# All four score strips of an attention step issued together in layer 1, and a second result buffer in the first expert round

### What does this kernel compute?

```python
x = x + xattn0(layernorm(x), ctx)              # attention "layer 0"
x = x + moe0(layernorm(x))                     # 16 experts, top 2, plus a shared expert
x = x + xattn1(layernorm(x), ctx)              # attention "layer 1"
x = x + block(layernorm(x))                    # causal attention "layer 2", then 8 experts, top 2

def xattn1(q, k, v):                           # per sequence
    qh, kh, vh = split_heads(q @ w_q.T + b_q), split_heads(k @ w_k.T + b_k), split_heads(v @ w_v.T + b_v)
    attn = softmax(qh @ kh.T / sqrt(16))
    return merge_heads(attn @ vh) @ w_o.T + b_o
```

### What does the change do?

In layer 1 every engine but GpSimd gets a step of its own (full_step). TensorE issues all four groups' scores at once, strip beside strip, as soon as the first half of the spread keys is there. VectorE takes the four maxima ahead of the copies of the probabilities, with the additions of the expert outputs, the statistics and the moments between and behind them. ScalarE runs the four exponentials in a row. The keys are handed from ScalarE to GpSimd in two halves instead of one. In the first expert round the second block's result goes to a buffer of its own, so that its bias addition no longer waits for the first block's scatter; the first two experts' biases are copied later.

```diff
+        y_buf = set0[0][:, 0:2, :]
+
+        def out_of(k):
+
+            return y_buf if isinstance(k, int) and k == 1 else ysb
...
             def spread_keys(t, p):
-                pool.wait_ge(s_Ke, t + 1)
                 wait(pool, s_S, NG * (t - 1))
                 for c in range(DC):
+                    pool.wait_ge(s_Ke, DC * t + c + 1)
...
-            def keys_out(layer, t, p):
+            def keys_out(layer, t, p, outputs=0):
                 act.wait_ge(s_K, t + 1)
                 wait(act, s_Kbd, DC * (t - 1))
+                wait(act, s_res, outputs)
                 for c in range(DC):
-                    i = act.activation(Kt[p][:, c, :], ps_B[:, P * c:P * c + P], ACT.Identity,
-                                       bias=vec[:, 4 * layer + 2 + c:4 * layer + 3 + c])
-                i.then_inc(s_Ke, 1)
+                    act.activation(Kt[p][:, c, :], ps_B[:, P * c:P * c + P], ACT.Identity,
+                                       bias=vec[:, 4 * layer + 2 + c:4 * layer + 3 + c]).then_inc(s_Ke, 1)
...
+            def full_step(b, p, before, following):
+                t, q = NB + b, 1 - p
+                second = neighbour(1, b, 2)
+                if before:
+                    reciprocals_out(t - 1, q)
+                for g in range(NG):
+                    exponents(t, g, p)
+                keys_out(following, t + 1, q, t if before else 0)
+                queries_out(following, t + 1, q)
+                tokens_out(second, t + 2, p)
...
-                dve.wait_ge(s_first_i, 1)
-                for i in range(NR):
-                    biases(first_expert(dve, i), i)
...
+            def full_step(b, p, k):
+                t, q = NB + b, 1 - p
+                before, before2, before3 = (neighbour(1, b, -i) for i in range(1, 4))
+                second = neighbour(1, b, 2)
+                x, bx = stream[second], at(b, 2)
+                if before is not None:
+                    probs_out(t - 1, 3)
+                    reciprocals(t - 1, q)
+                    repeat_reciprocals(t - 1, q)
+                maxima(t, 0)
+                maxima(t, 1)
+                if before is not None:
+                    heads_out(t - 1, q)
+                if second == 1:
+                    add_outputs(b + 2, p, k)
+                    dve.wait_ge(s_com, b + 3)
+                if second == 2:
+                    dve.wait_ge(s_xl, NB + bx + 1)
+                maxima(t, 2)
+                stats_of(x, bx, p)
+                dve.wait_ge(s_st, t + 3)
+                maxima(t, 3)
+                moments_of(p)
+                if before2 is not None:
+                    x2, bx2 = stream[before2], at(b, -2)
+                    dve.wait_ge(s_res, t - 1)
+                probs_out(t, 0)
+                if before2 is not None:
+                    dve.bn_stats(stats2[p][:, :], x2[:, bx2, :]).then_inc(s_st2, 1)
+                if before is not None:
+                    residual(stream[before], t - 1, at(b, -1))
+                if before2 is not None:
+                    dve.wait_ge(s_st2, t - 1)
+                probs_out(t, 1)
+                if before2 is not None:
+                    dve.bn_aggr(mv2[p][:, :], stats2[p][:, :]).then_inc(s_mv2, 1)
+                normalise(x, t + 2, bx, p)
+                values_out(neighbour(1, b, 1), t + 1, q)
+                probs_out(t, 2)
...
+                if layer == 2:
+                    dve.wait_ge(s_first_i, 1)
+                    for i in range(NR):
+                        biases(first_expert(dve, i), i)
...
-                wait(dve, s_sum, 32 * k + 16 if not isinstance(k, int) or k else 0)
-                dve.tensor_tensor(ysb[:, :, :], ps_y[:, :].rearrange("p (h d) -> p h d", h=2),
+                wait(dve, s_sum, 0 if isinstance(k, int) else 32 * k + 16)
+                dve.tensor_tensor(out_of(k)[:, :, :], ps_y[:, :].rearrange("p (h d) -> p h d", h=2),
...
+            def all_scores(t, p):
+                pe.wait_ge(s_Qe, t + 1)
+                wait(pe, s_PT, NG * t)
+                for c in range(DC):
+                    pe.wait_ge(s_Kbd, DC * t + c + 1)
+                    for g in range(NG):
+                        rows = slice(RG * g, RG * g + RG)
+                        i = pe.matmul(ps_S[g][:, BT * c:BT * c + BT], Qt[p][rows, c, :],
+                                      Kbd[p][rows, c, :, :].rearrange("p h k -> p (h k)"),
+                                      start=(c == 0), stop=True, skip_group_check=True)
+                        if c == DC - 1:
+                            i.then_inc(s_S, 1)
...
+            def full_step(b, p, k):
+                t, q = NB + b, 1 - p
+                before, following, second = (neighbour(1, b, i) for i in (-1, 1, 2))
+                all_scores(t, p)
+                if before is not None:
+                    spread_reciprocals(t - 1, q, t + 1, 0)
+                    weigh_values(t - 1, 1, q)
+                keys(following, t + 1, q, t - 1 if before is not None else NB)
+                queries(following, t + 1, q)
+                turn_probs(t, 0)
+                if before is not None:
+                    output(before, t - 1, q, 0)
+                turn_probs(t, 1)
+                values(following, t + 1, q, t if before is not None else NB)
+                turn_probs(t, 2)
+                weigh_values(t, 0, p)
+                turn_probs(t, 3)
+                tokens(second, t + 2, p, k)
```

More of the change, by code:

```diff
@@ L834, in add_block @@
                     for h in range(2):
-                        pool.indirect_dma_start(out_rows[:, :], row_of(tok_i[:, h:h + 1]), ysb[:, h, :], None,
+                        pool.indirect_dma_start(out_rows[:, :], row_of(tok_i[:, h:h + 1]), out_of(k)[:, h, :], None,
                                                 bounds_check=NT - 1, oob_is_err=False,
@@ L988, in step @@
                     for_ffn = layer != 1 and neighbour(layer, b, -4) == layer
-                    if before:
+                    if layer == 1:
+                        full_step(b, p, before, following)
+                        return
+                    after_full = layer == 2 and isinstance(b, int) and b == 0
+                    if before and not after_full:
                         exponents(t - 1, 3, q)
-                    if following is not None:
+                    if following is not None and not after_full:
                         tokens_out(following, t + 1, q)
@@ L1017, in attention @@
                         weight_out(3)
+                    else:
+                        tokens_out(layer, t0 + 1, 1)
                 for b in range(FIRST):
@@ L1453, in step @@
                     following, second = (neighbour(layer, b, i) for i in range(1, 3))
+                    if layer == 1:
+                        full_step(b, p, k)
+                        return
+                    after_full = layer == 2 and isinstance(b, int) and b == 0
                     if second is not None:
                         x, bx = stream[second], at(b, 2)
-                        if second == 1:
-                            add_outputs(b + 2, p, k)
-                            dve.wait_ge(s_com, b + 3)
                         if second == 2 and isinstance(b, int):
-                            dve.wait_ge(s_xl, NB + bx + 1 if layer == 1 or b < 3 else 2 * NB)
+                            dve.wait_ge(s_xl, NB + bx + 1 if b < 3 else 2 * NB)
                     if before2 is not None:
                         x2, bx2 = stream[before2], at(b, -2)
-                        residual(x2, t - 2, bx2)
+                        if not after_full:
+                            residual(x2, t - 2, bx2)
                     if second is not None:
@@ L1467, in step @@
                         dve.wait_ge(s_st, t + 3)
-                    if before is not None:
+                    if before is not None and not after_full:
                         probs_out(t - 1, 2)
@@ L1681, in weigh @@
                 for h in range(2):
-                    i = dve.tensor_scalar(ysb[:, h, :], ysb[:, h, :],
+                    i = dve.tensor_scalar(out_of(k)[:, h, :], out_of(k)[:, h, :],
                                           meta[:, bass.ds(k, 1), h, bass.ds(e, 1)].rearrange("p o w -> p (o w)"), None, ALU.mult)
@@ L1742, in keys @@
                 pe.wait_ge(s_xTe, t + 1)
-                wait(pe, s_Ke, t)
+                wait(pe, s_Ke, DC * t)
                 wait(pe, s_res, outputs)
@@ L1818, in output @@
                 pe.wait_ge(s_On, t + 1)
-                pe.wait_ge(s_Ke, keys_done)
+                wait(pe, s_Ke, DC * keys_done)
                 for c in range(DC):
@@ L1918, in step @@
                     for_ffn = layer != 1 and neighbour(layer, b, -4) == layer
-                    if before is not None:
+                    if layer == 1:
+                        full_step(b, p, b // 2 + 1 if isinstance(b, int) else k + 1 - p)
+                        return
```

(6 more changed lines are left out.)

### What does the profiler show before the change?

How to read it: one execution, slowest core, us unless ns; L and a number is a source line. 1 busy time by engine, 2 the same in 40 slices (tenths; PEclk the granted TensorE clock), 3 DMA queues, 4 the chain that set the end, 5 groups by cost and what they waited for, 6 DMA issues and landing times.

```text
span 999.0 us, 22894 instructions
## 1 busy us (share of the span) xinstructions
PE 922.0 (92%) x6745; PEld 734.6 (74%) x6746; DVE 557.8 (56%) x1441; ACT 545.2 (55%) x2235; POOL 436.8 (44%) x816
## 2 busy tenths in 40 slices
PE   6999999797899899999999999997969999999994
PEld 5787877555776577777777777765858888888884
DVE  3787888774443688888877787888401011110111
ACT  4787876511222477677777888765423333333332
POOL 4343434561441457677544333356534422422232
PEclk9999999888999999999999999988989999999998
DMA  6721230154874111111000000029776521542211
GB/s 195 204 75 56 77 126 24 65 197 141 256 239 137 43 39 43 39 37 37 2 2 7 12 17 11 11 68 340 194 227 207 129 41 34 130 122 29 43 34 28
DMA packets 76258, 92.84 MB, mean 93 GB/s; under 512 B 12932, under 2 KB 67532, under 8 KB 76172
## 3 DMA queue, kind: packets, MB, share of 16 engines
q1 hardware_dynamic: 51888, 49.36, 16.3%
q0 software_dynamic: 15968, 34.51, 13.1%
q10 hardware_dynamic: 8316, 7.91, 2.5%
HBM read 55.85 MB, written 37.20 MB: 93 GB/s over the span
## 4 chain that ended last, share of the span: by engine, by line
PE 70%; DVE 7%; ACT 7%; POOL 5%; issue 5%; DMA 3%; POOLq 0%; SPq 0%; ACTq 0%; DVEq 0%
PE bank L1898 12%; PE bank L1907 11%; PE bank L1777 6%; PE bank L1791 6%; ACT Pr L935 5%; PE bank L1821 4%; PE bank L1754 4%; PE bank L1762 4%; PE bank L1805 4%; POOL xg_d L785 3%; PE bank L2050 2%; PE bank L1747 2%; PE bank L2080 2%; PE bank L1893 2%; PE bank L2084 2%
## 5 line engine op out<-in xcount | busy, mean ns | idle before, releaser
L935 ACT ACTIVATE Pr<-bank,negm 128x128 f32<-128x128 f32 x768 | 274.1, 385 | 44.1 <-DVE negm L1137 39.5
L935 ACT ACTIVATION_READ_ACCUMULATOR Pr<-bank,negm 128x1 f32 x768 | 171.9, 224 | 0.0
L1675 DVE TENSOR_TENSOR room<-bank,b_cur 128x512 f32<-128x512 f32 x21 | 14.5, 692 | 235.9 <-PE bank L1907 200.8
L1137 DVE TENSOR_REDUCE negm<-bank 128x4 f32<-128x512 f32 x192 | 131.0, 684 | 25.8 <-PE bank L1777 12.6
L1144 DVE COPY PT<-bank 128x512 f32<-128x512 f32 x192 | 130.3, 679 | 17.0 <-PE bank L1791 9.8
L1791 PE MATMUL bank<-ident,Pr 128*128 128x128 f32 x768 | 116.1, 280 | 10.5 <-ACT Pr L935 10.4
L1777 PE MATMUL bank<-room,Qt 32*128 32x256 f32 x768 | 109.3, 402 | 4.2 <-DVE PT L1144 4.2
L1791 PEld LDWEIGHTS bank<-ident,Pr 128*128 128x128 f32 x768 | 90.3, 143 | 28.9 <-ACT Pr L935 16.9
L637 POOL TENSOR_TENSOR note<-eps 128x1 f32<-128x1 f32 x93 | 19.5, 210 | 186.0 <-DVE room L1682 115.1
L978 ACT ACTIVATE PT<-bank,b_cur 128x256 f32<-128x256 f32 (+1 forms) x84 | 37.6, 448 | 96.7 <-PE bank L1898 96.6
L1898 PE MATMUL bank<-room,w 128*128 128x256 f32 (+1 forms) x352 | 81.8, 362 | 3.1 <-ACT room L971 1.6
(11 more groups left out here) (308 smaller groups left out, 1867.8 us busy)
## 6 DMA issues: line engine op xcount, KB each, us to landing
yg_d<-zeros SPq DMA_DIRECT2D x32, 256.0 KB, 2.5
w<-in_L_ffn_e_w SPq DMA_DIRECT2D x8, 1024.0 KB, 10.0
w<-in_L_ffn_e_w POOLq DMA_DIRECT2D x6, 1024.0 KB, 7.5
XL<-xg_d SPq DMA_DIRECT2D x23, 256.0 KB, 3.5
room<-xg_d SPq DMA_DIRECT2D x22, 265.0 KB, 2.9
yg_d<-XL ACTq DMA_DIRECT2D x22, 256.0 KB, 3.3
ctx<-in_ctx SPq DMA_DIRECT2D x32, 128.0 KB, 2.1
XL<-in_L_ffn_e_w POOLq DMA_DIRECT2D x4, 1024.0 KB, 7.9
```

The costliest lines, as they stand in the source:

```text
L935: i = act.activation(Pr[g % 2][:, j, :], ps_S[g][:, P * j:P * j + P], ACT.Exp, bias=negm[g][:, j:j + 1], accum_out=sums[p][:, h:h + 1])
L1137: dve.tensor_reduce(negm[g][:, :], ps_S[g][:, :].rearrange("p (h k) -> p h k", h=HG), AX_X, ALU.max, negate=True).then_inc(s_max, 1)
```

### What were the times without the change?

| what | before |
|---|---|
| median of three runs | 1000.86 us (1000.1 to 1004.85) |
| profiled execution: its own time / span | 1000.89 us / 999.0 us |
| TensorE (PE) busy | 922.0 us, 92% |
| VectorE (DVE) busy | 557.8 us, 56% |
| ScalarE (ACT) busy | 545.2 us, 55% |
| GpSimd (POOL) busy | 436.8 us, 44% |
| 390 to 410 us, inside layer 1: PE / DVE / ACT / POOL busy | 19.38 / 17.18 / 14.92 / 14.08 us of 20 |
| same stretch: granted clock | 1.00 |

### Did it help?

New time over old: 1.0273, so slower.

| what | before | after |
|---|---|---|
| median | 1000.48 us (998.32 to 1004.85, 4 runs) | 1029.6 us (1028.24 to 1031.87, 4 runs) |
| ratio after / before | | 1.0273, 95% interval 1.024 to 1.0305 |
| profiled execution: its own time / span | 1000.89 / 999.0 us | 1028.24 / 1026.6 us |
| span up to the first scores of layer 1 | 339.75 us | 337.94 us |
| layer 1 (first scores to the first scores of layer 2) | 165.25 us | 198.74 us |

The kernel became 2.7% slower. Layer 1 lost 33.5 us; everything behind it won 4.1 us. The 1.8 us ahead of layer 1 are not told apart from the change from run to run: in three traces of kernels with the old code there, the first scores of layer 1 came at 338.81, 339.75 and 342.47 us.

What follows compares the result with a forecast made beforehand. The prediction took a closed loop through GpSimd, TensorE and VectorE to bound layer 1 at 12.6 us a step: +25 us there, less 3 us in the first expert round, net +22 us, so 1023 us, range 1004 to 1040.

Steps and rivals of the forecast that it cites:

- a loop: Layer 1: late moments, GpSimd's chain, spread keys, scores and maxima wait on each other; 12.6 us per step instead of 10.2 to 10.3.
- The count of steps: Layer 1: ten full steps lose 23 us, three others lose about 3, three win about 1; sum +25 us.
- the ten full steps: Layer 1 steps with both the gathers and the second normalisation; forecast to lose 23 us together.
- three early ones: Layer 1 steps without the second normalisation; forecast to lose about 3 us together.
- three late ones: Layer 1 steps without gathers; forecast to win about 1 us together.
- the size of the loop: Layer 1: 7.35 us on GpSimd, about 0.5 us last scores, some 4.8 us VectorE and handovers; 12.6 us.
- a fall of TensorE's granted clock: Layer 1, in the new gaps: would lengthen the loop further; no size given.
- the forecast (25 us): Layer 1: summed loss of +25 us over its steps, before the first expert round's gain.
- The other case of the forecast: Layer 1: overlooked slack, VectorE's work sets steps of about 9.9 us, kernel near 991 us; faster given 0.13.
- the joint issue: Layer 1 on TensorE: eight score matmuls in one go, two runs of 1.13 us becoming one of perhaps 1.5 us.
- the second buffer: First expert round: removes TensorE's 5.44 us wait, but the third block meets the single buffer again; 3 us counted.

### Why was the prediction right on the direction and the cause, and where its sizes missed?

**The main cause was named and is shown.** The kernel became slower because VectorE now takes the moments of sequence t+2 behind all four maxima of sequence t. The forecast said that this closes a loop: moments, GpSimd's chain, spread keys, scores, maxima, moments. Each half of that has its run. With the moments moved ahead of the maxima again (the additions and the reciprocals with them) and everything else of the change kept, the kernel took 991.4 us instead of 1029.6. With nothing but the late statistics and moments put into the kernel before, it took 1041.19 us against 1001.24. Layer 1 went from 165.25 to 198.74 us with the change, to 157.6 with the moments early, and to 203.9 with the late moments alone. The loop closes through GpSimd's queue: the root that waits for the moments stands in it ahead of the spread that the scores wait for, with two gathers, the output bias and the second normalisation between them, 7.38 us in the kernel after and 7.35 before. No run changed GpSimd's order, so whether an earlier spread would open the loop too is not shown.

**The count of steps held.** The forecast let the ten full steps lose 23 us, three early ones without the second normalisation lose about 3, and three late ones without gathers win about 1. In the kernel after, the first three lost 2.4 us (33.9 together against 31.5 before), the last three won 0.8 (29.4 against 30.2), and the ten full ones lost 31.8 (135.4 against 103.6). So the miss lies in the full steps.

**The step that missed is the size of the loop in the real run.** The forecast put the loop at 12.6 us: 7.35 us on GpSimd, 0.5 us for the last scores, 4.8 us on VectorE. It named a fall of TensorE's granted clock as something that would lengthen the loop, but left it out of the sum. It fell: in six of the ten full steps the scores ran at 0.50 to 0.61, and these steps took 13.9 to 14.2 us, the other four 12.55 to 12.94. In one step at the low clock the handover from the spread keys to the first maxima measured 1.59 us, as the scores took 2.09 us, and VectorE's part 5.28 us, 0.41 us of it a wait for a product of TensorE. With filler products ahead of the scores, which held the clock at 1.00, the three terms measured 7.39, 0.78 and 4.78 us in one step, and the full steps 12.52 to 12.96 us. So GpSimd's and VectorE's terms were right at the full clock, and the 0.5 us for the last scores were too little at either. The fillers took the ten full steps from 135.4 to 128.2 us, so the clock is worth 7.2 us of layer 1's loss of 33.5, most of the 8.5 us by which the forecast (25 us) fell short. The section "HAM oscillation — how this bites in real kernels" of the Trainium skill's page "TensorE: Matmul & The Clock Gate" describes this pattern for waits on DMA, matmul bursts between waits that each begin at the lower clock; the trace agrees in six of the ten full steps, here with waits for the spread keys, and in the other four the scores ran at 1.00. The low clock is a consequence of the loop: with the moments early it is 1.00 over the whole of layer 1, with the late moments alone in the kernel before it is 0.89 in the full steps, and with the fillers the kernel still took 1028.09 us, and TensorE still waited for the keys in every full step.

**The other case of the forecast** was that the loop has slack, VectorE's work sets a step of about 9.9 us, and the kernel ends near 991 us. With the moments late it did not come: TensorE waited for the spread keys in every full step. The kernel with the moments early ended there, with full steps of 10.0 us on average and 991.4 us, but that VectorE sets its step is not shown: VectorE was busy for 134.94 of the 157.6 us of layer 1, TensorE for 141.17.

**The scores themselves became shorter than forecast.** The forecast gave the joint issue 1.5 us; at the full clock it takes 1.15 us where nothing interrupts it, for twice the matmuls that one run of 1.13 us held before. With the moments early the layer is 7.7 us shorter than before, but that kernel also has the rest of the new order, and no run has the four strips alone, so how much of the 7.7 us is theirs stays open. In the change as made, TensorE waits 32.1 us for the spread keys in layer 1.

**The first expert round.** The forecast gave 3 us for the second buffer, because the third block meets the single buffer again. With the buffer alone put into the kernel before, it took 999.04 us against 1001.24, a ratio of 0.9973 (0.995 to 0.9997), and its trace is 3.6 us shorter behind layer 1. The size was close, but partly by luck, as the reason was not the one given: the third block's addition waits for TensorE and not for the buffer, and what came back is TensorE's wait for the next block's rows, 5.82 us instead of 2.68.

### What carries over to other kernels?

When the order of one engine changes, look for what another engine's queue holds between the value that now comes later and its own next result, as everything queued behind the wait moves with it. The slack is the time by which that result comes ahead of its use: in the kernel before, the keys were spread 1.9 us before the scores that read them began (399.95 and 401.87 us), and the moments came 0.69 us behind the start of the scores; after the change they came 7.05 us behind it in the step looked at. Write down the ring of waits across steps and add it up; if a value for step t+2 is now taken behind work that needs the keys of t, and the keys of t+1 stand behind that value, the sum round the ring is the new step. Here two small operations of 0.42 and 0.17 us, statistics and moments, moved a few places, outweighed a halving of the score time, and moving them back made the change a gain of 1% (991.4 us against 1001.24, ratio 0.9873 to 0.9928), about 2 us of which the buffer alone also brings.

### What did the runs show of the hardware that was not expected?

Eight float32 score matmuls over four strips of 32 rows (16 records in the trace) took 1.15 us, as long as four of them over two strips (8 records, 1.13 us), so the step from two strips to four was almost free. The section "Measured speedup vs the span model" of the Trainium skill's page "TensorE: Matmul & The Clock Gate" gives 3.07 times for four strips of 32 rows; the traces here show the doubling from two to four, and no run here has a single strip.

Eight filler products ahead of the scores, 1.9 us of TensorE in each step, kept the granted clock at 1.00 over ten steps in which it had been 0.89 on average, and gave back 7.2 us there. The last three steps, whose scores do not wait for the keys, took 2.6 us longer with them (32.0 instead of 29.4), and the kernel gained nothing that can be told from its spread (1028.09 against 1029.6 us).
